# A graph kernel: the first stage's one-hot operands laid out four tiles innermost, its destinations only counted, and the in-degrees summed from slot records

## The chip, the cores and the metric

The kernel runs on one core of a Trainium2 chip. The metric is the device time of one execution in microseconds. A core has TensorE (PE, matmuls; PEld is its weight load), VectorE (DVE), ScalarE (ACT), GpSimd (POOL), SyncE (SP) and 16 DMA engines.

## The reference, cut to what matters

A graph of 6250 nodes (64 features) and 200,000 edges goes through four layers. Only the first forms weighted degrees; its `counts` are the input `edge_weight`:

```python
in_deg = jnp.maximum(jax.ops.segment_sum(counts, dst, num_segments=N), 1.0)
out_deg = jnp.maximum(jax.ops.segment_sum(counts, src, num_segments=N), 1.0)
...
w = counts * keep * jax.lax.rsqrt(out_deg[src] * in_deg[dst])
m_in = jax.ops.segment_sum(w[:, None] * h_s2d[src], dst, num_segments=N)
...
# second layer: the mean over the edges that arrive at a node
cnt = jax.ops.segment_sum(jnp.ones((e.shape[0],), e.dtype), col, num_segments=x.shape[0])
...
# fourth layer, three times
msg = x[src] * edge_atten
agg = jax.ops.segment_sum(msg, dst, num_segments=n)
```

The edges come sorted by destination. So the edges that arrive at a node stand in a row, from `first` (the count of all edges to nodes before it) on, `cnt` of them.

## The kernel before, in words

The program is a sequence of stages. Each is a block of its own: all engines start it together, and SP and POOL clear semaphores between two of them. The order is `prepare`, then seven stages of the first three layers (`nodes0`, `edges0`, `nodes1`, `edges1`, `nodes2`, `edges2`, `nodes3`), then `take_slots`, `scatter_rows` and `dense_layers` for the fourth layer. Within a stage the order on each engine is that of the code; the engines meet at semaphores.

**`prepare`** (lines 178 to 418) loads edges in columns of 128, one per partition, splits each node number into its low 7 bits (`lo`) and the rest (`hi`, 49 values), and cuts the weight into three bf16 parts that add up to it. Its loop (L318) goes over 98 supers of 16 tiles of 128 edges, with two sets of buffers. Per super VectorE makes, for w = 0 (sources) and w = 1 (destinations), the one-hots of `hi` over 49 columns (L323), those of `lo` over 128 columns (L327), and the products of the first with the three weight parts (L332). The tile is the innermost index of all of them: from one column to the next of the same tile it is 16 bf16 numbers, 32 bytes. TensorE adds up in PSUM, tile by tile: for sources the three weighted parts (L402, 147 columns), for destinations the plain one-hots and the three parts (L404, 196 columns). Behind the loop a tail on 128 x 49 numbers (L337 to L388) makes `cnt`, `first`, the index lists and the roots of both degrees. SP meanwhile zeroes `spread` and the accumulators in HBM and copies arrays (L241 to L253), and waits for all that at the stage's end.

**`take_slots`** (lines 2172 to 2226) fetches for each node the records of up to 64 edges, from `first` on. A record holds the source and the fourth layer's weight, two words. POOL issues 49 gathers (L2192), one for 128 nodes, and VectorE then makes five bf16 fields of them: `lo` and `hi` of the source and three parts of the weight, zero past `cnt` (L2205 to L2225). The gathers of `gather_ends` (L1084, used in three stages) fetch rows of 64 numbers in the same way, 256 bytes.

**`scatter_rows`** (lines 2229 to 2348) turns fields by TensorE and makes one-hots again on VectorE (L2322, L2326) and products (L2331), here with four tiles innermost: 4 bf16 numbers, 8 bytes, from column to column. Its matmuls (L2277) are of 98 columns. The node stages begin with a layernorm (L638: a sum over 3136 numbers in groups of 64). At the end the program reads `unsorted` and, where it is above zero (edges out of order, or more than 64 to a node), computes all again on a general path; with these inputs it does not.

Of the kernel before, what the change touches and what calls it, by code (L numbers as in the profile page):

```python
# [56 lines left out]
CAP = 64  # L57
LASTN = NODES - (NT - 1) * P
# [28 lines left out]
class Core:  # L87

    def __init__(self, nc, ctx):  # L90
# [21 lines left out]
        self.unsorted = sb("unsorted", [1, 1], I32)  # L112
        self.trash = sb("trash", [P, 1])
# [64 lines left out]
def prepare(c, x_in, src_cols, dst_cols, ew_cols, ew1_cols, dst_seq, dst_prev, src_rows, attr_g):  # L178
# [1981 lines left out]
class Slots:  # L2160

    def __init__(self, c, ctx):

        def sb(name, shape, dt):
            return ctx.enter_context(c.nc.sbuf_tensor("slots_" + name, shape, dt))

        self.fields = sb("fields", [P, FIELDS, NTP, CAP], BF16)
        self.ident = sb("ident", [P, P], BF16)
        self.values = sb("values", [P, P, UQ], BF16)

def take_slots(c, slots, recs):

    nc = c.nc
    ctx, sb, sem, sems = stage(c, "take_slots")
    fields = slots.fields
    with ctx:
        rec = sb("rec", [P, NT, 2 * CAP], I32)
        part = sb("part", [P, NT, CAP], I32)
        left = sb("left", [P, NT, CAP])  # L2180
        col_i = sb("col_i", [P, P], I32)
        slot = sb("slot", [P, CAP])
        made, step = sem("made"), sem("step")
        weight = rec[:, :, :].bitcast(F32).rearrange("p n (s k) -> p n s k", k=2)[:, :, :, 1]
        node = rec[:, :, :].rearrange("p n (s k) -> p n s k", k=2)[:, :, :, 0]
        block = ctx.enter_context(nc.Block())

        @block.gpsimd
        def _(g):
            g.iota(col_i[:, :], pattern=[[1, P]], base=0, channel_multiplier=0).then_inc(made, 1)  # L2190
            for t in range(NT):
                g.indirect_dma_start(rec[:, t, :], None, recs[:, :],  # L2192
                                     bass.IndirectOffsetOnAxis(ap=c.first_idx[:, t:t + 1], axis=0))\
                    .then_inc(c.gathered[0], 16)

        @block.vector
        def _(v):
            v.wait_ge(made, 1)
            v.tensor_copy(slots.values[:, :, :], bcast(col_i[:, :].unsqueeze(2), [P, P, UQ])).then_inc(step, 1)
            v.tensor_copy(slot[:, :], col_i[:, 0:CAP]).then_inc(step, 1)  # L2200
            v.tensor_copy(slots.ident[:, :], c.ident[:, :]).then_inc(step, 1)
            v.memset(fields[:, :, NT:NTP, :], 0.0).then_inc(step, 1)
            v.wait_ge(c.gathered[0], 16 * NT)
            v.wait_ge(step, 4)
            v.tensor_scalar(part[:, :, :], node, P - 1, None, ALU.bitwise_and).then_inc(step, 1)  # L2205
            v.wait_ge(step, 5)
            v.tensor_copy(fields[:, 0, 0:NT, :], part[:, :, :]).then_inc(step, 1)
            v.wait_ge(step, 6)
            v.tensor_scalar(part[:, :, :], node, 7, None, ALU.logical_shift_right).then_inc(step, 1)
            v.wait_ge(step, 7)  # L2210
            v.tensor_copy(fields[:, 1, 0:NT:2, :], part[:, 0:NT:2, :]).then_inc(step, 1)
# [8 lines left out]
            for j in range(PARTS - 1):  # L2220
                v.wait_ge(step, 12 + 2 * j)
                v.tensor_tensor(left[:, :, :], left[:, :, :], fields[:, 2 + j, 0:NT, :], ALU.subtract)\
                    .then_inc(step, 1)
                v.wait_ge(step, 13 + 2 * j)
                v.tensor_copy(fields[:, 3 + j, 0:NT, :], left[:, :, :]).then_inc(step, 1)  # L2225
    clear(c, sems)

# [375 lines left out]
```

## Time and profile before

| | |
|---|---|
| median of 3 runs | 13925.37 us (13915.72 to 13930.27) |
| the profiled execution's own time | 13906.89 us |
| its span | 13905.3 us |
| busy: PE, PEld, DVE | 8892.1, 5436.1, 6205.4 us |
| busy: ACT, POOL | 2043.7, 7536.8 us |
| the granted clock, mean | 0.911 |

The span is cut by stages: `prepare` ends near 1044 us, the edge stages take up to about 10800, `take_slots` runs from 10918 to 11008, `scatter_rows` and the dense layers follow. A busy share over the whole span therefore says little about `prepare`; the windows below are of single stretches. In the tables of lines, the time behind the bar is busy time in all and the mean of one in ns, then the engine's idle time ahead and what ended it. A matmul's own duration includes its drain, so the distance from one start to the next says what it costs in a row of them.

### The profile page before, as it was taken

How to read it: one execution, taken by the hardware profiler on the slowest of the kernel's cores; microseconds unless marked ns; L12 is line 12 of the kernel's file. 1: busy time of each engine (PE TensorE's matmuls, PEld its weight loads, DVE VectorE, ACT ScalarE, POOL GpSimd, SP SyncE). 2: the span in 40 equal slices, each digit the busy share in tenths (PEclk: the TensorE clock that was granted, in tenths of full speed). 3: DMA queues.
4: the chain of work that ended last, by engine and by line, in shares of the span. 5: the costliest groups of instructions: out<-in, count | busy, mean ns of one | idle time of the engine just before them, and what ended most of it. 6: DMA issues, size and time to landing. Idle time of an engine off the chain costs nothing. (4 is left out here: it accounts for less than half of the span.)

```text
span 13905.3 us, 136987 instructions
## 1 busy us (share of the span) xinstructions
PE 8892.1 (64%) x39626; PEld 5436.1 (39%) x39626; DVE 6205.4 (45%) x9292; ACT 2043.7 (15%) x3450; POOL 7536.8 (54%) x6600
## 2 busy tenths in 40 slices
PE   8994443444443444435887785666666388799999
PEld 4443333333333333333443343333333277734343
DVE  5554555555555555552222222555555488700000
ACT  0000000000000000001111111222222255500000
POOL 0006888888888888884777774777777300000000
PEclk9999999999999999997889986777777698899999
DMA  9004555555555555543444442555555233387876
GB/s 406 5 0 88 91 91 92 90 92 91 90 90 92 92 90 92 91 76 72 104 107 104 107 104 54 144 146 148 148 147 147 64 144 142 139 310 267 293 267 227
DMA packets 1941964, 1787.78 MB, mean 129 GB/s; under 512 B 971911, under 2 KB 1764074, under 8 KB 1914442
## 3 DMA queue, kind: packets, MB, share of 16 engines
q1 hardware_dynamic: 948186, 1257.70, 28.4%
q0 software_dynamic: 386880, 374.80, 16.0%
q10 hardware_dynamic: 606816, 154.16, 4.9%
q8 instruction: 55, 0.90, 0.0%
q14 instruction: 27, 0.22, 0.0%
HBM read 1290.69 MB, written 521.85 MB: 130 GB/s over the span
## 5 line engine op out<-in xcount | busy, mean ns | idle before, releaser
L879 POOL DMA_INDIRECT acc<-edges_to_acc,edges_acc_idx x1576 | 2496.5, 1584 | 486.2 <-issue 480.0
L1035 PE MATMUL psQ<-ident,edges_v_s 128*64 128x128 f32 x1568 | 405.3, 414 | 2828.8 <-issue 2828.8
L893 POOL DMA_INDIRECT edges_rows<-node_table,edges_idx x1568 | 1637.4, 1044 | 481.0 <-issue 454.2
L1743 POOL DMA_INDIRECT edges_rows<-node_table,edges_idx x1568 | 1620.7, 1034 | 492.1 <-issue 468.1
L1345 POOL DMA_INDIRECT edges_rows<-node_table,edges_idx x1568 | 1479.6, 944 | 604.1 <-issue 465.0
L1035 PEld LDWEIGHTS psQ<-ident,edges_v_s 128*64 128x64 f32 x1568 | 210.6, 159 | 3002.6 <-issue 2974.3
L1364 DVE TENSOR_TENSOR_SCAN edges_scn<-edges_flg,edges_scn,psP 64x512 f32<-64x512 bf16 x392 | 498.6, 1272 | 1462.6 <-PE psP L1401 1462.6
L2424 PE MATMUL psP<-dense_chunk,h 128*64 128x512 f32 x2058 | 1056.4, 595 | 31.7 <-DMA dense_chunk<-at 30.2
L2277 PE MATMUL psP<-scatter_hot_w,scatter_oh 128*128 128x98 bf16 x9600 | 913.9, 271 | 216.4 <-DVE scatter_hot_w L2331 216.4
L953 DVE TENSOR_TENSOR edges_act_in<-edges_rows,psP 128x256 f32<-128x256 f32 x392 | 165.0, 421 | 1849.7 <-DMA edges_rows<-node_table,edges_idx 1849.7
L2277 PEld LDWEIGHTS psP<-scatter_hot_w,scatter_oh 128*128 128x128 bf16 x9600 | 867.1, 118 | 261.5 <-issue 251.3
L1064 ACT COPY edges_to_acc<-psP 128x256 f32<-128x256 f32 x392 | 146.0, 372 | 4801.7 <-PE psP L1042 4079.9
L404 PE MATMUL psQ<-prepare_hot,prepare_oh 128*128 128x196 bf16 x1568 | 849.8, 542 | 0.0
L2426 PE MATMUL psP<-dense_chunk,h 128*64 128x384 f32 x2058 | 834.3, 487 | 0.0
L1447 DVE BATCH_NORM_STATS2 dense_bn_stats<-dense_mid 64x6 f32<-64x448 f32 (+1 forms) x42 | 24.0, 609 | 1644.4 <-ACT dense_mid L2459 1644.4
L402 PE MATMUL psQ<-prepare_hot,prepare_oh 128*128 128x147 bf16 x1568 | 713.4, 455 | 38.4 <-DVE prepare_hot L332 38.4
L1042 PEld LDWEIGHTS psP<-edges_v_d,edges_same 128*128 128x128 f32 x3136 | 717.3, 334 | 14.3
L1776 DVE TENSOR_TENSOR_SCAN edges_scn<-edges_flg,edges_scn,edges_msg 64x512 f32<-64x512 bf16 x392 | 500.6, 1277 | 472.8 <-ACT edges_msg L1859 472.8
L1042 PE MATMUL psP<-edges_v_d,edges_same 128*128 128x64 f32 x3136 | 708.6, 408 | 0.0
L2302 ACT COPY scatter_stag<-psP 128x784 f32<-128x784 f32 x400 | 632.1, 1580 | 491.5 <-PE psP L2277 491.5
L1807 PE MATMUL psP<-ident,edges_rows 128*128 128x128 f32 x1568 | 350.1, 364 | 542.3 <-DMA edges_rows<-node_table,edges_idx 541.7
L995 DVE TENSOR_TENSOR_SCAN edges_scn<-edges_flg,edges_scn,psQ 64x512 f32<-64x512 bf16 x392 | 498.7, 1272 | 329.3 <-PE psQ L1035 329.3
(275 smaller groups left out, 14627.8 us busy)
## 6 DMA issues: line engine op xcount, KB each, us to landing
dense_chunk<-at SPq DMA_DIRECT2D x147, 3136.0 KB, 10.8
edges_drow<-spread SPq DMA_DIRECT2D x784, 256.0 KB, 4.4
at<-scatter_stag SPq DMA_DIRECT2D x50, 3136.0 KB, 9.1
scans<-edges_outr ACTq DMA_DIRECT2D x294, 512.0 KB, 5.9
spread<-prepare_zeros SPq DMA_DIRECT2D x98, 1024.0 KB, 16.4
edges_srow<-src_rows SPq DMA_DIRECT2D x392, 256.0 KB, 3.6
edges_flg<-flags SPq DMA_DIRECT2D x784, 128.0 KB, 3.7
edges_rows<-node_table,edges_idx POOLq DMA_INDIRECT x4704
```

Of the source, the lines that this page charges most:

```text
L402: pe.matmul(out_bins, oh[0][k][:, :, t], hot[0][k][:, 1:1 + PARTS, :, t], start=False, stop=False, skip_group_check=True)
L404: mm = pe.matmul(in_bins, oh[1][k][:, :, t], hot[1][k][:, :, :, t], start=False, stop=False, skip_group_check=True)
L879: g.indirect_dma_start(c.acc[t][:, :], bass.IndirectOffsetOnAxis(ap=acc_idx[r][:, t:t + 1], axis=0), to_acc[r][:, t, :], None, compute_op= ...
L893: g.indirect_dma_start(rows[u][:, t, :], None, c.table[:, :], bass.IndirectOffsetOnAxis(ap=idx[k][:, col:col + 1], axis=0))\
L1035: mm = pe.transpose(ps_t[r][:, t * P:(t + 1) * P], v_s[r][:, t, :], c.ident[:, :])
L1042: mm = pe.matmul(ps_m[:, t * F:(t + 1) * F], same[r][:, t, :], v_d[r][:, t, :], start=True, stop=True)
L1345: g.indirect_dma_start(rows[u][:, t, :], None, c.table[:, :], bass.IndirectOffsetOnAxis(ap=idx[k][:, col:col + 1], axis=0))\
L1743: g.indirect_dma_start(rows[u][:, t, :], None, c.table[:, :], bass.IndirectOffsetOnAxis(ap=idx[k][:, col:col + 1], axis=0))\
L2277: mm = pe.matmul(ps_rows[r][:, t, 0:2 * NT], oh[u % 2][:, q, :, e], hot_w[u % 2][:, p, q, :, e], start=(p == 0), stop=(p == PARTS - 1))
L2302: a.copy(stag[half][:, :, :, t0:t0 + STEP].rearrange("p b n t -> p t b n"), ps_rows[h][:, :, 0:2 * NT].rearrange("p t (b n) -> p t b n", b ...
L2424: pe.matmul(ps_sum[n % 2][0], c.h[:, s, :], chunk[m % RING][:, 0:4, :, q, :], start=(s == 0), stop=False, skip_group_check=True)
L2426: mm = pe.matmul(ps_sum[n % 2][1], c.h[:, s, :], chunk[m % RING][:, 4:NB, :, q, :], start=(s == 0), stop=False, skip_group_check=True)
```

## The change

- `prepare` lays out the one-hots and products with four tiles innermost, `[4 groups, columns, 4 tiles]`, as `scatter_rows` does, and takes the table of column numbers from `slots.values`, which now lives from the start on.
- Destinations are only counted: L404's matmul has 49 columns, and VectorE makes no products for them. The three products for sources become three operations, one for each part.
- `take_slots` follows `prepare` directly. It holds the tail, which is written anew, with the first indices ahead of the rest. The gathers wait for them (`placed`).
- A record has three words: source, the fourth layer's weight, the first layer's weight. VectorE adds the latter up over a node's slots: this is the weighted in-degree. The comparison of slot number and count runs before the wait for the gathers.
- The old `prepare` stays as `prepare_general` for the general path. The load of `ew1` at the start is gone from the first path.

```diff
 CAP = 64
+RW = 3
 LASTN = NODES - (NT - 1) * P
...
+        self.fields = sb("fields", [P, FIELDS, NTP, CAP], BF16)
+        self.ident = sb("ident", [P, P], BF16)
+        self.values = sb("values", [P, P, UQ], BF16)
+        self.number = sb("number", [P, CAP], F32)
...
+def prepare(c, slots, x_in, src_cols, dst_cols, ew_cols, dst_seq, dst_prev, src_rows, attr_g):
...
+    TQ = ST // UQ
+    with ctx:
...
+        oh = [[sb(f"oh{w}{k}", [P, TQ, P, UQ], BF16) for k in range(2)] for w in range(2)]
+        hot = [[sb(f"hot{w}{k}", [P, (1 + PARTS, 1)[w], TQ, NT, UQ], BF16) for k in range(2)] for w in range(2)]
...
+
...
+            v.sem_inc(oh_made, LEAD)
+            with v.Fori(0, ITERS) as i:
+                for k in range(2):
+                    n = i * 2 + k
+
+                    def of(a):
+                        return a[:, bass.ds(n * ST, ST)].rearrange("p (q e) -> p q e", e=UQ).unsqueeze(2)
+
+                    v.wait_ge(binned, n - 1 + LEAD)
+                    for w in range(2):
+                        v.tensor_tensor(hot[w][k][:, 0, :, :, :],
+                                        bcast(slots.values[:, 0:NT, :].unsqueeze(1), [P, TQ, NT, UQ]),
+                                        bcast(of(hi[w]), [P, TQ, NT, UQ]), ALU.is_equal).then_inc(oh_made, 1)
+                    for w in range(2):
+                        v.tensor_tensor(oh[w][k][:, :, :, :],
+                                        bcast(slots.values[:, :, :].unsqueeze(1), [P, TQ, P, UQ]),
+                                        bcast(of(lo[w]), [P, TQ, P, UQ]), ALU.is_equal).then_inc(oh_made, 1)
+                    v.wait_ge(oh_made, n * 7 + 1 + LEAD)
+                    for p in range(PARTS):
+                        v.tensor_tensor(hot[0][k][:, 1 + p, :, :, :], hot[0][k][:, 0, :, :, :],
+                                        bcast(of(parts[:, p, :]), [P, TQ, NT, UQ]), ALU.mult).then_inc(oh_made, 1)
+
+        @block.tensor
+        def _(pe):
+            pe.sem_inc(binned, LEAD)
+            pe.wait_ge(cleared, 1)
+            pe.matmul(out_bins, zeros[:, 0:P], zeros[:, 0:PARTS * NT], start=True, stop=False,
+                      skip_group_check=True)
+            pe.matmul(in_bins, zeros[:, 0:P], zeros[:, 0:NT], start=True, stop=False, skip_group_check=True)
+            with pe.Fori(0, ITERS) as i:
+                for k in range(2):
+                    pe.wait_ge(oh_made, (i * 2 + k) * 7 + 7 + LEAD)
+                    for t in range(ST):
+                        q, e = t // UQ, t % UQ
+                        pe.matmul(out_bins, oh[0][k][:, q, :, e], hot[0][k][:, 1:1 + PARTS, q, :, e],
+                                  start=False, stop=False, skip_group_check=True)
+                        mm = pe.matmul(in_bins, oh[1][k][:, q, :, e], hot[1][k][:, 0, q, :, e],
+                                       start=False, stop=False, skip_group_check=True)
+                    mm.then_inc(binned, 1)
...
+def take_slots(c, slots, recs):
...
+        rec = sb("rec", [P, NT, RW * CAP], I32)
...
+        word = rec[:, :, :].rearrange("p n (s k) -> p n s k", k=RW)
+        number = rec[:, :, :].bitcast(F32).rearrange("p n (s k) -> p n s k", k=RW)
+        node, weight1, weight = word[:, :, :, 0], number[:, :, :, 1], number[:, :, :, 2]
+        out_bins = c.psQ[:, 0, 0:PARTS * NT]
...
+        @block.gpsimd
+        def _(g):
+            g.memset(ones[:, :], 1.0).then_inc(made, 1)
+            g.wait_ge(placed, 1)
+            for t in range(NT):
+                g.indirect_dma_start(rec[:, t, :], None, recs[:, :],
+                                     bass.IndirectOffsetOnAxis(ap=c.first_idx[:, t:t + 1], axis=0))\
+                    .then_inc(c.gathered[0], 16)
...
+        @block.vector
+        def _(v):
+            v.memset(over[:, :], 0.0).then_inc(falls, 1)
+            v.memset(fields[:, :, NT:NTP, :], 0.0)
+            v.tensor_scalar(far[:, :], c.trash[:, :], float(EP - NP), None, ALU.add).then_inc(made, 1)
+            v.tensor_copy(c.cnt[:, :], in_bins).then_inc(step, 1)
+            v.tensor_reduce(deg[:, 1, :], out_bins.rearrange("p (j n) -> p n j", j=PARTS), AX, ALU.add)\
+                .then_inc(added, 1)
...
+            v.tensor_reduce(over_sum[:, :], over[:, :], AX, ALU.add).then_inc(falls, 1)
+
+            v.memset(t2[:, :], 0.0).then_inc(slotted, 1)
...
+            v.tensor_tensor(c.first[:, :], t0[:, :], within, ALU.add).then_inc(slotted, 1)
+            v.wait_ge(slotted, 4)
+            v.tensor_copy(c.first_idx[:, :], c.first[:, :]).then_inc(placed, 1)
+
...
+            v.wait_ge(judged, 1)
+            v.tensor_copy(c.unsorted[:, :], all_falls).then_inc(judged, 1)
+
+            v.wait_ge(c.gathered[0], 16 * NT)
+            v.tensor_scalar(slot_i[:, :, :], node, P - 1, None, ALU.bitwise_and).then_inc(step, 1)
+            v.wait_ge(step, 14)
+            v.tensor_copy(fields[:, 0, 0:NT, :], slot_i[:, :, :]).then_inc(step, 1)
+            v.wait_ge(step, 15)
+            v.tensor_scalar(slot_i[:, :, :], node, 7, None, ALU.logical_shift_right).then_inc(step, 1)
+            v.tensor_tensor(slot_w[:, :, :], weight, slot_m[:, :, :], ALU.mult).then_inc(step, 1)
+            v.wait_ge(step, 17)
+            v.tensor_reduce(deg[:, 0, :], slot_w[:, :, :], AX, ALU.add).then_inc(step, 1)
+            v.wait_ge(step, 18)
+            v.wait_ge(added, 1)
+            v.tensor_scalar(deg[:, :, :], deg[:, :, :], 1.0, None, ALU.max).then_inc(step, 1)
...
+            v.tensor_tensor(slot_w[:, :, :], weight1, slot_m[:, :, :], ALU.mult).then_inc(step, 1)
+            v.wait_ge(step, 22)
+            v.tensor_copy(fields[:, 2, 0:NT, :], slot_w[:, :, :]).then_inc(step, 1)
+            for j in range(PARTS - 1):
+                v.wait_ge(step, 23 + 2 * j)
+                v.tensor_tensor(slot_w[:, :, :], slot_w[:, :, :], fields[:, 2 + j, 0:NT, :], ALU.subtract)\
+                    .then_inc(step, 1)
+                v.wait_ge(step, 24 + 2 * j)
+                v.tensor_copy(fields[:, 3 + j, 0:NT, :], slot_w[:, :, :]).then_inc(step, 1)
+            v.wait_ge(rooted, 1)
+            v.reciprocal(c.rs_in[:, :], deg[:, 0, :]).then_inc(step, 1)
+            v.reciprocal(c.rs_out[:, :], deg[:, 1, :]).then_inc(step, 1)
...
         w0, w1, w2, w3 = ({k[7:]: v for k, v in ins.items() if k.startswith(f"L{n}_gnn_")} for n in range(4))
         first = (ins["x"], ins["src_cols"], ins["dst_cols"], ins["ew_cols"], ins["ew1_cols"],
                  ins["dst_seq"], ins["dst_prev"], ins["src_rows"], ins["attr_g"])
-        prepare(c, *first)
-        graph_layers(c, ins, w0, w1, w2)
         with ExitStack() as held:
             slots = Slots(c, held)
+            prepare(c, slots, ins["x"], ins["src_cols"], ins["dst_cols"], ins["ew_cols"],
+                    ins["dst_seq"], ins["dst_prev"], ins["src_rows"], ins["attr_g"])
             take_slots(c, slots, ins["recs"])
+            graph_layers(c, ins, w0, w1, w2)
             scatter_rows(c, slots)
...
-    recs = np.zeros((EP + CAP, 2), np.int32)
+    recs = np.zeros((EP + CAP, RW), np.int32)
     recs[:EP, 0] = src
+    ew = padded(a.pop("edge_weight"), 0)
     recs[:EP, 1] = ew1.view(np.int32)
+    recs[:EP, 2] = ew.view(np.int32)
```

On VectorE, in the loop of `prepare`, one super before (`hot`: one-hots of `hi`, and products with `parts`; `oh`: one-hots of `lo`):

```order
L323 TENSOR_TENSOR prepare_hot<-prepare_columns,prepare_hi 128x784
L323 REGISTER_ALU
L323 TENSOR_TENSOR prepare_hot<-prepare_columns,prepare_hi 128x784
L327 REGISTER_ALU
L327 TENSOR_TENSOR prepare_oh<-prepare_columns,prepare_lo 128x2048
L327 REGISTER_ALU
L327 TENSOR_TENSOR prepare_oh<-prepare_columns,prepare_lo 128x2048
L331 ISA
L332 REGISTER_ALU
L332 TENSOR_TENSOR prepare_hot<-prepare_hot,prepare_parts 128x2352
L331 REGISTER_ALU
L332 TENSOR_TENSOR prepare_hot<-prepare_hot,prepare_parts 128x2352
```

and of the change, from the second `hot` of a super on:

```order
L314 TENSOR_TENSOR prepare_hot<-slots_values,prepare_hi 128x784
L318 REGISTER_ALU
L318 TENSOR_TENSOR prepare_oh<-slots_values,prepare_lo 128x2048
L318 REGISTER_ALU
L318 TENSOR_TENSOR prepare_oh<-slots_values,prepare_lo 128x2048
L321 ISA
L323 REGISTER_ALU
L323 TENSOR_TENSOR prepare_hot<-prepare_hot,prepare_parts 128x784
L323 ISA
L323 TENSOR_TENSOR prepare_hot<-prepare_hot,prepare_parts 128x784
L323 ISA
L323 TENSOR_TENSOR prepare_hot<-prepare_hot,prepare_parts 128x784
```

The order is the same; behind the one-hots stand three products of 784 numbers in place of two of 2352.

On POOL, the gathers of the records before, between `nodes3` and `scatter_rows`:

```order
L1084 DMA ends<-scans,end_idx 128x64 x49
L1875 UNCONDITIONAL_BRANCH
L151 UNCONDITIONAL_BRANCH
L155 ISA
L145 UNCONDITIONAL_BRANCH
L2188 UNCONDITIONAL_BRANCH
L2190 IOTA take_slots_col_i 128x128
L2192 DMA take_slots_rec<-in_recs,first_idx 128x128 x49
L2177 UNCONDITIONAL_BRANCH
```

and of the change, between `prepare` and `nodes0` (whose first POOL operation is the last row):

```order
L147 UNCONDITIONAL_BRANCH
L382 UNCONDITIONAL_BRANCH
L384 MEMSET take_slots_ones 128x128
L387 DMA take_slots_rec<-in_recs,first_idx 128x192 x49
L354 UNCONDITIONAL_BRANCH
L153 UNCONDITIONAL_BRANCH
L157 ISA
L147 UNCONDITIONAL_BRANCH
L1037 UNCONDITIONAL_BRANCH
L1039 MEMSET nodes_turned_sb 1x896
```

The 49 gathers keep their number, grow from 128 to 192 words and stand some ten milliseconds earlier, ahead of all of `nodes0`'s work.

## Rows read from the trace of the kernel before

**Rows 1.** Windows in the first stage: stretch, its length, busy time (count), clock, DMA.

```profile
core 0: us, PE busy (x) PEld busy (x) DVE busy (x) ACT busy (x) POOL busy (x), PEclk, DMA share, GB/s
400.00:600.00 200.00, 200.00 (x633) 93.53 (x632) 116.39 (x118) 0.00 (x0) 0.00 (x0) 1.00 0.00 0
...
350.00:360.00 10.00, 10.00 (x33) 4.60 (x32) 5.79 (x7) 0.00 (x0) 0.00 (x0) 1.00 0.17 73
```

**Rows 2.** Groups of instructions by line, 0 to 1300 us, shapes apart.

```profile
L404 PE MATMUL psQ<-prepare_hot,prepare_oh 128*128 128x196 bf16 x1568 | 849.8, 542 | 0.0
...
L327 DVE TENSOR_TENSOR prepare_oh<-prepare_columns,prepare_lo 128x2048 bf16<-128x2048 bf16 x196 | 230.6, 1218 | 0.0
L323 DVE TENSOR_TENSOR prepare_hot<-prepare_columns,prepare_hi 128x784 bf16<-128x784 bf16 x196 | 102.2, 563 | 408.2 <-PE psQ L404 407.8 <-DVE prepare_parts L313 0.5
```

**Rows 3.** Timeline of TensorE near 407 us: start, duration, engine, line, operation.

```profile
406.58 0.54 PE L404 MATMUL psQ<-prepare_hot,prepare_oh 128*128 128x196 bf16 x1
...
406.94 0.45 PE L402 MATMUL psQ<-prepare_hot,prepare_oh 128*128 128x147 bf16 x1
...
407.21 0.54 PE L404 MATMUL psQ<-prepare_hot,prepare_oh 128*128 128x196 bf16 x1
```

**Rows 4.** Timeline of the scatter stage, its first tiles.

```profile
11016.25 1.22 DVE L2322 TENSOR_TENSOR scatter_oh<-slots_values,scatter_turn 128x2048 bf16<-128x2048 bf16 x1
...
11016.47 4.57 PE L2277 MATMUL psP<-scatter_hot_w,scatter_oh 128*128 128x98 bf16 x48 [6.04 <-DVE scatter_hot_w L2331]
11017.38 0.97 DVE L2326 TENSOR_TENSOR scatter_hot<-slots_values,scatter_turn 128x1568 bf16<-128x1568 bf16 x1
11018.39 2.75 DVE L2331 TENSOR_TENSOR scatter_hot_w<-scatter_hot,scatter_turn 128x1568 bf16<-128x1568 bf16 x3
```

**Rows 5.** From the page's groups: the scatter stage's weight loads.

```profile
L2277 PEld LDWEIGHTS psP<-scatter_hot_w,scatter_oh 128*128 128x128 bf16 x9600 | 867.1, 118 | 261.5 <-issue 251.3
```

**Rows 6.** Timeline of VectorE from the loop's first operation on.

```profile
37.07 1.04 DVE L323 TENSOR_TENSOR prepare_hot<-prepare_columns,prepare_hi 128x784 bf16<-128x784 bf16 x2 [0.48 <-DVE prepare_parts L313]
38.03 2.35 DVE L327 TENSOR_TENSOR prepare_oh<-prepare_columns,prepare_lo 128x2048 bf16<-128x2048 bf16 x2
...
40.30 2.67 DVE L332 TENSOR_TENSOR prepare_hot<-prepare_hot,prepare_parts 128x2352 bf16<-128x2352 bf16 x2
...
42.89 1.03 DVE L323 TENSOR_TENSOR prepare_hot<-prepare_columns,prepare_hi 128x784 bf16<-128x784 bf16 x2
```

**Rows 7.** Timeline of the first stage's end: closing matmuls and the tail's last operation.

```profile
1037.10 0.67 PE L407 MATMUL psQ<-prepare_zeros 128*128 128x147 f32 x2
...
1037.56 0.86 PE L409 MATMUL psQ<-prepare_zeros 128*128 128x196 f32 x2
...
1043.65 0.41 DVE L388 RECIPROCAL rs_out<-prepare_deg 128x49 f32<-128x49 f32 x1
```

**Rows 8.** Timeline of the records' fetch: iota, first and last of 49 gathers, VectorE.

```profile
10918.48 0.23 POOL L2190 IOTA take_slots_col_i<- 128x128 int32 x1 [33.23 <-ACTq L2177]
...
10919.17 0.96 POOL L2192 DMA_INDIRECT take_slots_rec<-in_recs,first_idx  x1 [0.46 <-issue]
...
10979.11 0.95 POOL L2192 DMA_INDIRECT take_slots_rec<-in_recs,first_idx  x1 [0.30 <-issue]
10981.57 1.79 DVE L2205 TENSOR_SCALAR take_slots_part<-take_slots_rec 128x3136 int32<-128x3136 int32 x1 [61.97 <-DMA take_slots_rec<-in_recs,first_idx]
...
10988.86 3.42 DVE L2214 TENSOR_TENSOR take_slots_left<-take_slots_slot,cnt 128x3136 f32<-128x3136 f32 x1
...
11006.34 1.79 DVE L2225 CAST slots_fields<-take_slots_left 128x3136 bf16<-128x3136 f32 x1
```

**Rows 9.** Timeline of the first layernorm: a sum over 3136 numbers.

```profile
1045.80 3.42 DVE L638 TENSOR_REDUCE nodes_ln_mean<-x 128x49 f32<-128x3136 f32 x1
```

**Rows 10.** One line's instructions: gathers of 256 bytes, least, median and most ns.

```profile
L1084 POOL DMA_INDIRECT ends<-scans,end_idx x147: 940/944/3410, 6285.0 to 10884.3; - x147
```

**Rows 11.** From the page's groups: gathers of the last edge stage.

```profile
L1743 POOL DMA_INDIRECT edges_rows<-node_table,edges_idx x1568 | 1620.7, 1034 | 492.1 <-issue 468.1
```

**Rows 12.** Window over the first scatter matmuls, columns as in rows 1.

```profile
11016.40:11017.40 1.00, 0.93 (x11) 0.94 (x12) 1.00 (x2) 0.00 (x0) 0.00 (x0) 0.50 0.00 0
```

More of the change, by code:

```diff
@@ L112, in __init__ @@
         self.unsorted = sb("unsorted", [1, 1], I32)
+        self.fall_sum = sb("fall_sum", [P, 1])
         self.trash = sb("trash", [P, 1])
@@ L172, in stage, with __init__, sb @@
     return ctx, sb, sem, sems
-def prepare(c, x_in, src_cols, dst_cols, ew_cols, ew1_cols, dst_seq, dst_prev, src_rows, attr_g):
+class Slots:
+    def __init__(self, c, ctx):
+        def sb(name, shape, dt):
+            return ctx.enter_context(c.nc.sbuf_tensor("slots_" + name, shape, dt))
+        self.fields = sb("fields", [P, FIELDS, NTP, CAP], BF16)
+        self.ident = sb("ident", [P, P], BF16)
+        self.values = sb("values", [P, P, UQ], BF16)
+        self.number = sb("number", [P, CAP], F32)
@@ L179, in prepare, with prepare_general @@
+def prepare_general(c, x_in, src_cols, dst_cols, ew_cols, ew1_cols, dst_seq, dst_prev, src_rows, attr_g):
     nc = c.nc
@@ L2157, in layer_nodes @@
     clear(c, sems)
[L2160 to L2211, printed above, removed]
-            v.tensor_scalar(fields[:, 1, 1:NT:2, :], part[:, 1:NT:2, :], float(NT), None, ALU.add)\
-                .then_inc(step, 1)
-            v.tensor_tensor(left[:, :, :], bcast(slot[:, :].unsqueeze(1), [P, NT, CAP]),
-                            bcast(c.cnt[:, :].unsqueeze(2), [P, NT, CAP]), ALU.is_lt).then_inc(step, 1)
-            v.wait_ge(step, 10)
-            v.tensor_tensor(left[:, :, :], left[:, :, :], weight, ALU.mult).then_inc(step, 1)
-            v.wait_ge(step, 11)
-            v.tensor_copy(fields[:, 2, 0:NT, :], left[:, :, :]).then_inc(step, 1)
[L2220 to L2226, printed above, removed]
@@ L2543, in build @@
             c.round = "general_"
-            prepare(c, *first)
+            prepare_general(c, *first)
             sort_edges(c, ins["dst_cols"], ins["dst_seq"], ins["attr_rows"])
@@ L2584, in arrays @@
         dst_seq=dst.reshape(P, EC), dst_prev=prev.reshape(P, EC),
-        ew_cols=cols(padded(a.pop("edge_weight"), 0)),
+        ew_cols=cols(ew),
         ew1_cols=cols(ew1), recs=recs,
```

177 lines of the change are left out of this document (added).

## The prediction, made before the change was run

> **What bounds the kernel now.** I read the time by stretches first, to see whether the stage that the change touches is on the path and which engine fills it. In a 200 us stretch of the first stage TensorE is busy for all 200.00 us at a granted clock of 1.00 (the 2.4 GHz level), VectorE for 116.39, and no DMA runs; DMA is down to a share of 0.17 by 350 to 360 us [rows 1]. So neither the zero-fill nor the loads set the end of the stage: TensorE does. The groups of instructions say so from the other side: L323, VectorE's first operation of a super, has 408.2 us of idle time before it, 407.8 of them ended by TensorE's L404 [rows 2]. Nothing of a later stage can begin before this one ends, since stages are separate blocks. So each microsecond saved here is one off the span, until VectorE is late.
>
> Then TensorE's own starts, one after the other: L404 (196 columns) at 406.58, L402 (147) at 406.94, L404 at 407.21 [rows 3]. So 0.36 us go to 196 columns and 0.27 to 147, 1.84 ns per column in both: the time is in the columns that are streamed, and nothing fixed, weight load included, shows beside it. A pair takes 0.63 us, a super of 16 pairs 10.1, and 98 supers 994 us. Here neighbouring columns of an operand lie 16 tiles, 32 bytes, apart.
>
> **TensorE after the change.** The scatter stage already has the new layout: four tiles innermost, 8 bytes from column to column. There 48 matmuls of 98 columns take 4.57 us with a weight load before each [rows 4], at most 95 ns each, 0.97 ns per column. I price the new pair so: 147 + 49 = 196 columns at 0.97 is 191 ns, a super 16 x 191 = 3.05 us. The lower bound is no limit, as VectorE comes first (below). The upper bound is that a weight load of 118 ns [rows 5] is never covered: 143 + 48 + 2 x 118 = 427 ns a pair, 6.83 us a super. I take 3.05, because in [rows 4] loads of 118 ns do run behind matmuls at a pitch of 95. That needs less than 4.66 us to be off the path.
>
> **VectorE after the change.** Its unhindered pitches are in the first super, when nothing held it: two hot starts later (37.07 to 38.03) 0.96 us have gone, so 0.48 for 784 elements; two one-hots of 2048 take 2.27 (38.03 to 40.30); two products of 2352 take 2.59 (40.30 to 42.89); together 5.82 [rows 6]. Removed are the two products; added are three of 784. By these pitches (2.27/2 = 1.135 for 2048, 0.48 for 784: 0.518 ns per element plus 0.074) one of 784 costs 0.48, three 1.44. A super is 0.96 + 2.27 + 1.44 = 4.67 us. Whether the four-wide runs keep that rate is shown by the scatter stage: 1.22 us for 2048 elements and 0.97 for 1568 [rows 4], against a mean of 1.218 for 2048 in the old layout [rows 2]. So it is the same rate. An operation that reads what the one just before it wrote shows a little more there: 11017.38 to 11018.39 is 1.01 for 1568, where 0.518 x 1568 + 74 = 0.89. The new products read the first hot, written four operations earlier, so I count none of it; counted once a super it is 0.12 x 98 = 12 us, the upper end. It cannot be less than the pitches.
>
> So the bound changes to VectorE: 98 x 4.67 = 457.7 us from 37.07, where the first hot starts now [rows 6] (the small operations ahead of it that come and go stand under the wait for the loads or are worth under 0.1), to 494.8. TensorE then has the last super, 3.05, and the closing zero matmuls (1037.10 to 1038.42, 1.32 [rows 7], a little fewer columns now): 499.1 against 1038.42. **First stage: -539.3 us.** The zero-fill, over by 360 us, still lies under it with some 140 us to spare.
>
> **The slot records.** The fetch moves from ahead of the scatter stage to behind the first stage. It stood alone on the path there and does so here: 49 gathers from 10919.17 to 10979.11, 1.249 us apart, data at 10981.57, 62.4 us in which VectorE waits [rows 8]. The number of blocks stays equal (one boundary moves with the stage), so I set those off. Ahead of the gathers: VectorE now has the copy of the counts, two matmuls on it, the scan, two sums and the cast; by the same chain in the tail of before (all the small operations, 1038.42 to 1044.06, are 5.6 us [rows 7]) I take 3.0, against 0.7 before for POOL's iota (10918.48 to 10919.17 [rows 8]). What else the old tail held runs beside the gathers, as does the comparison with the counts (3.42, was behind them). Behind the gathers VectorE had 26.6 us (10981.57 to 11008.13 [rows 8]). That loses the comparison, 3.45, and gains a product with the weights, 3.45, a sum over 3136 elements, 3.45 by the layernorm's [rows 9], and small ones, 1.1 (L388, one of the two reciprocals, is 0.41 [rows 7]): 31.2. Sum of this part: before 5.6 + 0.7 + 62.4 + 26.6 = 95.3, after 3.0 + 62.4 + 31.2 = 96.6: **+1.3 us.**
>
> Two of these prices are not shown in the trace. A record row grows from 512 to 768 bytes per partition. Gathers of 256 bytes (L1084) take POOL 944 ns in the median [rows 10], as long as those of 512 in [rows 8]; so the issue sets the pitch, and I take no change. If bytes set it after all it is half as much again, 31 us; less than now it cannot be. The words of a field lie 12 bytes apart instead of 8: 1.79 us for 3136 integers means two a cycle with a step already [rows 8], so none; at the float pace, 3.42, the two integer operations cost 3.3 more.
>
> Beside gathers VectorE was idle before, and now works for about 6 us. In the last edge stage, where VectorE is busy much of the time, L1743 takes 1034 ns in the mean [rows 11] against 944 for L1084 alone: 0.09 for each of the five gathers concerned, 0.5 us. The Trainium skill's page "SBUF — State Buffer" (SBUF: two separate sides) says that a VectorE operation in a two-port mode shuts GpSimd out of the ports that it writes its descriptors through, for as long as it runs. By that rule up to those 6 us would be added, and the sum would be -532 instead of -538; the rows above give 0.5, and no row of before shows the case itself.
>
> **The sum.** -539.3 + 1.3 = -538.0. The profiled execution took 13906.89 us for a span of 13905.3, so 13369 on its terms. The median of the three runs, 13925.37, is 18.5 above it; on its terms the forecast is **13387 us**. With 12, 31 and 3.3 us of costs not shown, and some 10 us for runs that differ by 14 among themselves, the likeliest case alone reaches from 13370 to 13435.
>
> **Rivals.**
> - **TensorE stays the bound** (chance 0.04): a 49-column matmul of 48 ns covers no weight load, and the wait of 0.63 us a pair is replaced by 0.43. At 6.83 us a super the loop ends at 42 + 98 x 6.83 + 1.3 = 712.6 and the stage saves 325.8: 13601 us. For it: the cover per load halves from 95 to 48 on every second matmul. Against: loads of 118 ns already overlap one another at that pitch [rows 4 and 5].
> - **The clock falls** (0.02): TensorE would be busy some 65% instead of 100%, and at half pace a super takes 6.1 us: end at 642, 13530 us. Against: the 48 matmuls of [rows 4] began at a granted 0.50, the 1.2 GHz level, [rows 12], after 6.04 us of idling, and still took 4.57. The Trainium skill's page "TensorE: Matmul & The Clock Gate" (Back-to-back issue gap) gives N/1.2 ns for N columns at the low clock, an estimate of 123 ns for 147: under the 143 by the row, so the rule has the operand's step and not the clock as the limit, and agrees with the rows.
> - **VectorE loses its two elements per cycle** (0.02) in this nesting: 1.04 ns per element, 8016 elements and seven fixed parts make 8.85 us a super, the stage ends at 37 + 867 + 4 = 908 and saves 130: 13797 us. Only the rows of the scatter stage speak against it.
> - **Slower** (0.01): the change would not do what it says. The kernel repeats the whole graph on a general path when the sum of falls and of counts over 64 is above zero, and both are now formed in another block. From the first count above zero on, all from the first stage up to the records' fetch comes again, over 10.8 ms: some 24.3 ms. Against: the counts come from the same 49 one-hot columns, whole numbers, through the same three operations.
>
> The likeliest has 0.91. **Range:** 13350 to 13450 leaves out the four rivals, 0.09, and a little of its own case. What lies within 0.2%, 28 us, of the time before cannot be told from no change; all cases but the last are faster by more: faster 0.98, same 0.01, slower 0.01.
>
> **What would show it.** After the change VectorE should be busy nearly without a gap from 37 to 495 us, at 4.7 us a super, with the idle time before its first hot gone, and TensorE should now wait for VectorE's products, about 1.6 us in each super, with starts some 0.14 and 0.05 us apart in turn. The first gather of records should start near 504 us, with the pitch of 1.25 kept, and the block should last about 97 us. All stages behind should have the durations of before. I am wrong if TensorE's pairs take over 290 ns, if an idle time before the hots stays, if the 49 gathers take over 70 us, or if a later stage changes by more than a few microseconds.

## The result, and the profile after

The changed kernel takes **13384.01 us** in the median of 4 runs (13378.11 to 13389.56), the one before 13925.77 in 4 runs beside it: ratio 0.9614, 95% interval 0.9602 to 0.9627. Forecast were 13387 and a range of 13350 to 13450. The profiled execution took 13383.5 us, its span is 13381.8.

The first stage by windows (columns as in rows 1), and its groups of instructions (0 to 720 us, shapes apart):

```profile
200.00:300.00 100.00, 68.58 (x696) 59.95 (x697) 100.00 (x151) 0.00 (x0) 0.00 (x0) 0.56 1.01 424
400.00:500.00 100.00, 68.08 (x680) 59.64 (x680) 94.31 (x150) 1.28 (x1) 0.20 (x1) 0.57 0.00 0
```

```profile
L338 PE MATMUL psQ<-prepare_hot,prepare_oh 128*128 128x147 bf16 x1568 | 305.4, 318 | 182.2 <-DVE prepare_hot L323 182.2
...
L323 DVE TENSOR_TENSOR prepare_hot<-prepare_hot,prepare_parts 128x784 bf16<-128x784 bf16 x294 | 147.4, 550 | 0.0
L314 DVE TENSOR_TENSOR prepare_hot<-slots_values,prepare_hi 128x784 bf16<-128x784 bf16 x196 | 100.7, 550 | 0.5 <-DVE prepare_parts L300 0.5
```

The roles have changed hands. In [rows 1] TensorE had no gap and VectorE 116 of 200 us; now VectorE has none and TensorE 69 of 100. The 408 us that L323 of before waited for TensorE [rows 2] are 0.5 us ahead of L314, and TensorE waits 182 us for VectorE's products. One super on VectorE, and TensorE's starts in one:

```profile
302.33 1.03 DVE L314 TENSOR_TENSOR prepare_hot<-slots_values,prepare_hi 128x784 bf16<-128x784 bf16 x2
303.29 2.34 DVE L318 TENSOR_TENSOR prepare_oh<-slots_values,prepare_lo 128x2048 bf16<-128x2048 bf16 x2
305.56 1.50 DVE L323 TENSOR_TENSOR prepare_hot<-prepare_hot,prepare_parts 128x784 bf16<-128x784 bf16 x3
306.99 1.03 DVE L314 TENSOR_TENSOR prepare_hot<-slots_values,prepare_hi 128x784 bf16<-128x784 bf16 x2
```

```profile
299.84 0.32 PE L338 MATMUL psQ<-prepare_hot,prepare_oh 128*128 128x147 bf16 x1
299.98 0.23 PE L340 MATMUL psQ<-prepare_hot,prepare_oh 128*128 128x49 bf16 x1
300.03 0.32 PE L338 MATMUL psQ<-prepare_hot,prepare_oh 128*128 128x147 bf16 x1
```

From hot to hot it is 4.66 us (302.33 to 306.99), and a pair of matmuls starts 0.19 after the one before, where [rows 3] had 0.63. The closing zero matmuls end the stage, and the records follow (closing matmuls, gathers on POOL, VectorE beside and behind them):

```profile
496.95 0.50 PE L345 MATMUL psQ<-prepare_zeros 128*128 128x49 f32 x2
```

```profile
501.69 1.12 POOL L387 DMA_INDIRECT take_slots_rec<-in_recs,first_idx  x1 [2.78 <-DVE first_idx L422]
503.11 0.95 POOL L387 DMA_INDIRECT take_slots_rec<-in_recs,first_idx  x1 [0.30 <-issue]
504.36 3.51 POOL L387 DMA_INDIRECT take_slots_rec<-in_recs,first_idx  x1 [0.30 <-issue]
508.18 0.95 POOL L387 DMA_INDIRECT take_slots_rec<-in_recs,first_idx  x1 [0.30 <-issue]
```

```profile
503.63 3.42 DVE L443 TENSOR_TENSOR take_slots_slot_m<-slots_number,cnt 128x3136 f32<-128x3136 f32 x1
...
567.00 2.24 DVE L449 TENSOR_SCALAR take_slots_slot_i<-take_slots_rec 128x3136 int32<-128x3136 int32 x1 [59.89 <-DMA take_slots_rec<-in_recs,first_idx]
...
573.29 4.33 DVE L454 TENSOR_TENSOR take_slots_slot_w<-take_slots_rec,take_slots_slot_m 128x3136 f32<-128x3136 f32 x1
...
600.05 0.41 DVE L474 RECIPROCAL rs_out<-take_slots_deg 128x49 f32<-128x49 f32 x1
601.54 0.11 DVE L1051 MEMSET nodes_w<- 1x64 f32 x1 [1.08 <-PEq L147]
```

The stage ends at 497.45 in place of 1038.42: -541.0. VectorE begins the first node stage at 601.54 (1045.65 before): -444.1, so 96.9 us came in between; at the old place, ahead of the scatter stage, the lead grows by 90.4. Sum for the records: +6.5. The spans differ by 523.5 us; the 11 that are missing are lost in the last edge stage, 2108.9 us from its first gather to its last against 2097.4, whose code is the same. Such code varies: from the first gather of the first edge stage to the end, the same instructions took 12647.0 to 12675.9 us in ten profiled executions (this kernel and nine of those below). The one of before lies under all of them with 12639.4 (12729.8, less the 90.4 of the records).

### The profile page after: what moved, and what is told of

It is laid out like the page before. It is cut to its first block and busy times, and to the rows that moved or that the text cites. A ratio compares the mean times of both kernels' runs of the same rounds, so it can differ in the third digit from the quotient of the medians.

```text
span 13381.8 us, 137182 instructions
## 1 busy us (share of the span) xinstructions
PE 8211.1 (61%) x39626; PEld 5240.5 (39%) x39626; DVE 6090.5 (46%) x9390; ACT 2044.9 (15%) x3450; POOL 7549.7 (56%) x6599
## 5 line engine op out<-in xcount | busy, mean ns | idle before, releaser
L2139 PE MATMUL psQ<-edges_act,edges_w 128*64 128x512 f32 x784 | 593.5, 849 | 86.0 <-ACT edges_act L2167 84.7
```

The costliest lines, as they stand in the source:

```text
L2139: pe.matmul(ps_m[r], w2[:, :], act[r][:, :], start=True, stop=True).then_inc(mixed, 1)
```

## The experiments

The theory: before, TensorE's columns at a 32-byte step set the pitch of the stage; the change takes both the step and a quarter of the columns, and VectorE's operations set it now. Rivals: one of the two parts does it all; TensorE still sets the pitch; the records are longer for their bytes. Both operands of a matmul carry the step, and no run parts them. In the diffs `...` stands for code of no interest here.

**Layout alone**: the kernel before with the four-tile layout; destinations still get 196 columns and products. The shapes of the two buffers:

```diff
-oh = [P, P, ST]        hot = [P, 1 + PARTS, NT, ST]
+oh = [P, TQ, P, UQ]    hot = [P, 1 + PARTS, TQ, NT, UQ]
```

> The kernel before with the layout alone: four tiles innermost, both degrees still weighted in the first stage. My theory (the stage lasts as long as the slower of VectorE's operations and TensorE's columns, and a column costs 0.95 ns at a step of 8 bytes against 1.84 at 32): TensorE 343 columns, 0.33 us a pair, 5.2 us a super; VectorE two hots 0.95, two one-hots 2.27, six products of 784 at 0.48, 6.1 us a super, so VectorE bounds: the stage ends near 640 us, the time is 13527. Rival (the number of columns and products sets the time and the step nothing): no change, 13926.

Measured: 13521.91 (13517.41 to 13527.68), ratio 0.9715 (0.9699 to 0.9731). In its windows and VectorE's timeline:

```profile
200.00:300.00 100.00, 85.92 (x524) 62.23 (x523) 100.00 (x166) 0.00 (x0) 0.00 (x0) 0.73 1.01 425
```

```profile
304.81 1.03 DVE L328 TENSOR_TENSOR prepare_hot<-prepare_columns,prepare_hi 128x784 bf16<-128x784 bf16 x2
305.77 2.34 DVE L332 TENSOR_TENSOR prepare_oh<-prepare_columns,prepare_lo 128x2048 bf16<-128x2048 bf16 x2
308.04 2.94 DVE L338 TENSOR_TENSOR prepare_hot<-prepare_hot,prepare_parts 128x784 bf16<-128x784 bf16 x6
310.90 1.03 DVE L328 TENSOR_TENSOR prepare_hot<-prepare_columns,prepare_hi 128x784 bf16<-128x784 bf16 x2
```

VectorE bounds it, with six products in a super of 6.09 us (304.81 to 310.90).

**Count alone**: the changed kernel with the 32-byte step put back. The shapes again:

```diff
-oh = [P, TQ, P, UQ]    hot = [P, (1 + PARTS, 1)[w], TQ, NT, UQ]
+oh = [P, P, ST]        hot = [P, (1 + PARTS, 1)[w], NT, ST]
```

> The changed kernel with the old layout, 16 tiles innermost: only the counting and the records are left of the change. My theory: 196 columns at 1.84 ns are 0.36 us a pair, 5.8 us a super, TensorE bounds, the stage ends near 609 and the time is 13495. Rival 1 (the layout brings all): the stage as long as before, 13925. Rival 2 (VectorE's smaller work brings all): 13384, as the changed kernel.

Measured: 13511.03 (13503.25 to 13512.10), ratio 0.9706 (0.9690 to 0.9722). TensorE's starts and VectorE's wait:

```profile
300.02 0.28 PE L341 MATMUL psQ<-prepare_hot,prepare_oh 128*128 128x49 bf16 x1
300.13 0.46 PE L339 MATMUL psQ<-prepare_hot,prepare_oh 128*128 128x147 bf16 x1
300.40 0.28 PE L341 MATMUL psQ<-prepare_hot,prepare_oh 128*128 128x49 bf16 x1
```

```profile
602.03 1.04 DVE L316 TENSOR_TENSOR prepare_hot<-prepare_columns,prepare_hi 128x784 bf16<-128x784 bf16 x2 [1.24 <-PE psQ L341]
...
607.96 1.04 DVE L316 TENSOR_TENSOR prepare_hot<-prepare_columns,prepare_hi 128x784 bf16<-128x784 bf16 x2 [1.18 <-PE psQ L341]
```

Here TensorE bounds it, at 0.27 us for 147 columns as in [rows 3] and 5.93 us a super (602.03 to 607.96). With 5.8 expected, the stage ended at 626.6 and not near 609, and the kernel came out 16 us over the expected 13495. Each part alone is worth some 400 us (397 and 408 to the runs beside them), both together 542 and not 805: alone, each runs into the engine that the other relieves.

**No products** (the weighted out-degree is left out: VectorE doesn't form the products, TensorE multiplies zeros).

```diff
-for p in range(PARTS): v.tensor_tensor(hot[0][k][:, 1 + p, ...], hot[0][k][:, 0, ...], ..., ALU.mult)
```

> The changed kernel without the three products per super (their buffers hold zeros, so the weighted out-degree is left out). My theory, VectorE is the bound now: a super falls from 4.65 to 3.22 us, TensorE's 3.0 is just below, the stage ends near 358 instead of 497, some 140 us less: 13244; the zero-fill, over near 352, would be the next floor. Rival (TensorE with its weight loads is the bound): no change, 13384.

Measured: 13256.13 (13243.87 to 13262.71), ratio 0.9523 (0.9507 to 0.9539).

```profile
200.00:300.00 100.00, 94.47 (x959) 78.84 (x957) 97.65 (x120) 0.00 (x0) 0.00 (x0) 1.00 1.01 425
```

A super lasts 3.23 and 3.46 us in turn and both engines are nearly full; the stage ends at 370.6 where 358 was expected. TensorE's own pace, forecast at 3.05, lies just under that: it starts a pair every 0.187 us here, 2.99 for 16.

**The 49 columns twice**, the second time into an unused bank:

```diff
+pe.matmul(c.psP[:, 1, 0:NT], oh[1][k][:, q, :, e], hot[1][k][:, 0, q, :, e], start=True, stop=True, ...)
```

> The changed kernel with the 49-column matmul of each tile issued once more into spare PSUM: 16 more weight loads and matmuls a super. My theory: TensorE goes from 3.0 to 3.8 us a super, under VectorE's 4.65, no change: 13384 within 10. Rival (TensorE or its weight loads bound the stage): 98 x 0.75 us more, 13458.

Measured: 13383.48 (13380.61 to 13385.73), ratio 0.9616 (0.9600 to 0.9632). The added work fills a gap and costs nothing:

```profile
200.00:300.00 100.00, 85.11 (x1035) 77.78 (x1036) 100.00 (x152) 0.00 (x0) 0.00 (x0) 0.64 1.01 425
```

**All matmuls twice**: as above, and the 147 columns too.

```diff
+pe.matmul(c.psP[:, 2, 0:PARTS * NT], oh[0][k][:, q, :, e], hot[0][k][:, 1:1 + PARTS, q, :, e], start=True, stop=True, ...)
+pe.matmul(c.psP[:, 1, 0:NT], oh[1][k][:, q, :, e], hot[1][k][:, 0, q, :, e], start=True, stop=True, ...)
```

> The changed kernel with every matmul of the first stage issued twice (the second one into a PSUM bank that nothing reads). Theory: the pair of 0.19 us becomes 0.38 us, 16 of them 6.0 us per super, which is past VectorE's 4.66; TensorE bounds the stage, VectorE waits 1.4 us per super, the stage gains 98 x 1.36 = +133 us and the kernel takes 13517 us. The same run tells what the clock is worth: I expect the granted clock of the stage at 1.00 again and edges0 behind it perhaps at 1.00 too, with edges0 still 5070 us long within 3 us. Rival 1: the second matmuls are hidden as those of 49 columns were: 13384. Rival 2: the clock of edges0 matters, and a busy stage in front of it makes edges0 shorter by some us: under 13510.

Measured: 13530.78 (13515.07 to 13540.34), ratio 0.9721 (0.9706 to 0.9736). The first edge stage starts at 862.85 against 731.01, 131.8 later where 133 were forecast. TensorE is the bound at 0.37 us for two pairs, at a granted clock of 1.00:

```profile
200.00:300.00 100.00, 100.00 (x1072) 89.24 (x1070) 78.86 (x117) 0.00 (x0) 0.00 (x0) 1.00 1.01 424
```

The kernel as a whole came out 14 us over the expected 13517. In the profiled execution, 13540.34 us, the scatter stage alone is 21.5 us longer than in the changed kernel (1160.9 against 1139.4), with the same code. The granted clock of the first edge stage was 0.50 here too, where 1.00 had been thought possible, so the run doesn't tell what that clock is worth.

**Records of four words**:

```diff
-RW = 3
+RW = 4
```

> The changed kernel with slot records of four words (1024 bytes a gather in place of 768, the word behind the three unread), so that VectorE reads nodes and weights at a step of 16 bytes. Theory: a gather's pitch is set by its issue and by the 128 descriptors, not by its bytes: 1.25 us again and the 49 in 65 us (+- 1); the reads of nodes (2.24 us at 12 bytes, 1.79 at 8) and the products (4.33 against 3.43) cost what they do at 12 bytes or more, up to 16/8 of the 8-byte price. Rival: bytes set the pitch, x 1024/768, the 49 gathers take 83 to 87 us.

Measured: 13401.99 (one run). POOL and VectorE:

```profile
508.72 0.95 POOL L387 DMA_INDIRECT take_slots_rec<-in_recs,first_idx  x1 [0.30 <-issue]
```

```profile
566.49 2.94 DVE L449 TENSOR_SCALAR take_slots_slot_i<-take_slots_rec 128x3136 int32<-128x3136 int32 x1 [60.09 <-DMA take_slots_rec<-in_recs,first_idx]
...
574.15 5.70 DVE L454 TENSOR_TENSOR take_slots_slot_w<-take_slots_rec,take_slots_slot_m 128x3136 f32<-128x3136 f32 x1
```

A gather of 1024 bytes takes what one of 768 does, so the bytes don't set the pitch: the 49 last 65.5 us (500.98 to 566.49) as in the changed kernel (65.3). The step costs VectorE: 1.79, 2.24, 2.94 us for the integers and 3.43, 4.33, 5.70 for a product at 8, 12, 16 bytes. That is some 4 us of the 18 that this run lies above the changed kernel; the others a single run can't tell from the spread of executions.

**The comparison behind the gathers**: L443 moved behind the wait for them.

```diff
-v.tensor_tensor(slot_m[:, :, :], ..., ALU.is_lt)
 v.wait_ge(c.gathered[0], 16 * NT)
+v.tensor_tensor(slot_m[:, :, :], ..., ALU.is_lt)
```

> The changed kernel with the comparison of slot numbers (3.42 us on VectorE) put behind the wait for the gathers. Theory: a two-input float operation on VectorE holds the gather that is issued beside it; without it the third gather takes 0.95 us and not 3.51, the 49 gathers take 62.7 us and not 65.3, the part behind them 3.4 us more; the kernel is the same within 2 us. Rival: the third gather is long for another reason (the first descriptors, a queue): it takes 3.5 us again, and the part behind the gathers is 3.4 us longer without anything for it.

Measured: 13383.42 (one run). The third gather:

```profile
504.29 0.95 POOL L387 DMA_INDIRECT take_slots_rec<-in_recs,first_idx  x1 [0.30 <-issue]
```

It takes 0.95 again, so L443 had held it for 2.56 us. The 49 gathers now start within 60.3 us (501.61 to 561.89) and not 62.8, and the comparison takes its 3.4 behind them, as expected.

**The first layernorm beside the gathers**: moved from the node stage to ahead of the wait for the records.

```diff
+layernorm_relu(v, c, s, ln_step, 0, ln_rooted)
...
+v.tensor_tensor(c.x[:, :, :], c.x[:, :, :], c.h[:, :, :], ALU.add)
 v.wait_ge(c.gathered[0], 16 * NT)
```

> The changed kernel with the layernorm of the first node stage (a reduce, four operations with two float inputs, another reduce, the small ones, the addition to x: some 24 us of VectorE) moved in front of the wait for the 49 gathers, where VectorE stands idle for 60 us; nothing is left out. Theory of the held gather: each of the four or five two-input operations of 3.4 us holds one gather by about 2.6 us, the two reduces none: gathers +10 to +13 us, the node stage -24: 13384 - 12 = 13372 (13366 to 13378). Rival 1: any VectorE work costs the gathers what it lasts: no gain, 13384. Rival 2: the held gather was a single event: 13384 - 24 = 13360.

Measured: 13377.76 (13370.41 to 13380.28), ratio 0.9614 (0.9601 to 0.9627): 6 us less by the medians, an interval that doesn't part it from the changed kernel; by the profile the first edge stage starts 3.3 us earlier. Gathers, VectorE beside them, and TensorE's first wait in the node stage:

```profile
507.32 0.95 POOL L389 DMA_INDIRECT take_slots_rec<-in_recs,first_idx  x1 [0.30 <-issue]
...
511.08 3.02 POOL L389 DMA_INDIRECT take_slots_rec<-in_recs,first_idx  x1 [0.30 <-issue]
```

```profile
506.18 3.40 DVE L956 TENSOR_REDUCE take_slots_ln_mean<-x 128x49 f32<-128x3136 f32 x1
...
509.84 3.44 DVE L960 TENSOR_TENSOR h<-x,take_slots_ln_mean 128x3136 f32<-128x3136 f32 x1
```

```profile
616.10 1.67 PE L999 MATMUL psQ<-ident,nodes_rows 128*64 128x128 f32 x7 [116.39 <-DMA nodes_w<-in_L_gnn_b_d2s]
```

Beside the reduce a gather takes 0.95, beside each of the four operations with two inputs 3.02 to 3.86: together +9.4 us (10 to 13 forecast). The rest of the gain went where nobody had looked: the node stage is 12.0 us shorter (106.8 against 118.8) and not 24, since with the layernorm gone, the fetch of the node stage's weights, which had lain under it, became the wait.

**Three operations a super**: both hots, both one-hots and the three products in one operation each. Elements of an operation:

```diff
-hot[0], hot[1]: 784 each; oh[0], oh[1]: 2048 each; three products of 784
+hot: 1568; oh: 4096; prod: 2352
```

> The changed kernel with VectorE's seven operations per super made into three: both hot operands in one, both one-hot operands in one, the three products in one (the small operands are laid out super by super so that one access pattern covers them); TensorE's matmuls are the same in number and shape. Theory: VectorE bounds the stage, an operation costs a fixed part beside its elements. From the two sizes of comparison (2048 a lane 1.17 us apart, 784 a lane 0.515 us apart) that is 0.52 ns an element and 0.11 us of fixed part; products 0.50 us for 784. Four operations fewer at 0.07 to 0.11 us: super 4.655 -> 4.2 to 4.4 us, 98 supers -25 to -44, 13384 -> 13340 to 13359; VectorE without a gap, TensorE still waiting for it. Rival 1: the access pattern with one dimension more is slower an element, no gain or a loss (13384 or above). Rival 2: the fixed part is hidden when operations follow each other, no change: 13384.

Measured: 13364.24 (13354.47 to 13367.18), ratio 0.9601 (0.9588 to 0.9614).

```profile
299.74 0.97 DVE L316 TENSOR_TENSOR prepare_hot<-slots_values,prepare_hi 128x1568 bf16<-128x1568 bf16 x1
300.62 2.29 DVE L318 TENSOR_TENSOR prepare_oh<-slots_values,prepare_lo 128x4096 bf16<-128x4096 bf16 x1
302.82 1.38 DVE L321 TENSOR_TENSOR prepare_prod<-prepare_hot,prepare_parts 128x2352 bf16<-128x2352 bf16 x1
304.12 0.97 DVE L316 TENSOR_TENSOR prepare_hot<-slots_values,prepare_hi 128x1568 bf16<-128x1568 bf16 x1
```

The super is 4.38 us, the next stage starts 27.0 us earlier (VectorE at 471.82 against 498.79). Four operations fewer save 0.28 us, 0.07 each, as expected. By the medians it is 19.8 us under the changed kernel, short of the expected 25 to 44; the first edge stage starts 24.7 earlier (706.30), since the first block of the node stage waits 12.8 us for its scatter in place of 10.9. Why was not tried.

**With the weights ahead**: the last two together, and the node weights fetched beside the gathers.

```diff
 def take_slots(...):
...
+        @block.sync
...
+                sp.dma_start(w[0:F, k * F:(k + 1) * F], m).then_inc(weights, 16)
...
 def nodes0(...):
...
-                sp.dma_start(w[0:F, k * F:(k + 1) * F], m).then_inc(weights, 16)
```

> The three-operation kernel with the layernorm of the first node stage beside the gathers, as tried alone before (13378: -6 where -12 was expected), and with that stage's weights fetched beside the gathers too. Theory: what the layernorm alone lost is the weights' fetch, which the layernorm had covered: TensorE waited until 616.07 for their last DMA, 5.0 us after the first rows were staged at 610.96. With the fetch ahead TensorE starts 5 us earlier: this kernel is 6 + 5 = 11 us under the one with three operations alone (8 to 14), whatever that takes. Rival: the wait behind the layernorm is not the weights (or another takes its place): 6 us under it.

Measured: **13356.26** (13342.81 to 13359.65), ratio 0.9593 (0.9580 to 0.9606), the lowest of those that leave nothing out: 8.0 us under the three operations alone, the low end of the forecast. The two intervals overlap, so this rests on the profiles, which have 8.1 (first edge stage at 698.18 against 706.30). TensorE's wait now ends with POOL's fill, not with the weights:

```profile
586.36 1.68 PE L1012 MATMUL psQ<-ident,nodes_rows 128*64 128x128 f32 x7 [112.35 <-POOL nodes_turned_sb L1060]
```

## Why the prediction was right, and where it was not

- **TensorE's pair**: 191 ns forecast, 0.19 us measured, with weight loads of 117 to 127 ns before each matmul, covered also by 49 columns. That it is off the path is shown by the 49 columns doubled at no cost, and where it would decide by all of them doubled.
- **VectorE's super**: 4.67 forecast, 4.66 measured; the stage ended at 497.45 instead of 499.1, 98 supers at 0.015 us less. The products read the first hot with no added wait: the 12 us kept as an end did not come.
- **The records: the term that was mis-sized**, +1.3 forecast, +6.5 measured. The part ahead of the gathers was right (3.0: 498.71 to 501.69), and so was their size at no cost. Two bounds had been set aside. "VectorE beside gathers", put at 0.5 us and left out of the sum, was 2.6: the mean over L1743 [rows 11], 1034 ns, spread the cost over gathers that nothing holds (its median is 944, its longest 1928). The Trainium skill's page "SBUF — State Buffer" (SBUF: two separate sides) has a VectorE operation with two inputs in SBUF shut out a GpSimd operation that reads SBUF for the whole of its time; if a gather counts as one, all five such operations of 3.4 us tried beside the gathers agree (each held one gather, which ended 0.8 us after it), and the two reduces held none. And the step of 12 bytes, taken as free, cost 2.7: 0.45 on each of two integer reads and 0.9 on each of two products, where the forecast had thought only of the integers and put 3.3 on them as an end.
- **The profile's own time**: on its terms the forecast was 13369, and the profiled execution took 13383.5. Of the 14.6 us, 5.2 are the records, -1.7 the first stage, 11.5 the last edge stage, where before's profiled execution had been quick (2097.4 us; the eleven others have 2102.2 to 2113.0). So adding the 18.5 us between execution and median was a sound correction. That it came within 3 us is in part luck: by the records and the first stage the median should have been 3.5 us above 13387, and it lies 3.0 below; no run explains the 6.5 between, and the runs of this kernel differ by 11 among themselves.
- **A sign of being wrong came**: a later stage changed by more than a few microseconds, the last edge stage by 11.5. None of its code changed. With a single profile of before, whether the change lengthens it or that execution was quick stays open.
- **The rivals** fell: a pair takes 0.19 us, VectorE kept its rate (4.66 us a super) and nothing was repeated. The second rival, a falling clock, rested on a wrong reading: the 1.00 of [rows 1] is no measurement, and TensorE already ran at the 1.2 GHz level before (last section). Nothing in the sum hung on it, since the price of 8-byte columns came from matmuls that began at 0.50 [rows 12].

## What to carry to other kernels

Price a change for both engines of a producer and consumer: what one is relieved of counts only down to the pace of the other, so two edits worth 400 us each are worth 542 together. Before moving work under an idle stretch, look at what it had covered itself and at whether it has two inputs, since beside GpSimd's gathers that form cost 2.1 to 2.9 of its 3.4 us. An average over many operations of mixed forms bounds neither of them. A granted clock is to be checked against the duration of a known operation before anything is built on it.

## What the runs showed of the hardware

**The clock of before.** For one stretch of the first edge stage, before and after:

```profile
2757.00:3757.00 1000.00, 405.61 (x1858) 341.69 (x1857) 519.47 (x1101) 58.07 (x156) 811.22 (x618) 1.00 0.51 91
```

```profile
2757.00:3757.00 1000.00, 403.93 (x1848) 340.27 (x1848) 517.35 (x1097) 57.36 (x154) 811.66 (x618) 0.50 0.52 91
```

```profile
1038.82 0.63 PE L413 MATMUL psQ<-cnt,before 128*128 128x49 f32 x2 [0.40 <-DVE cnt L337]
```

```profile
499.34 0.63 PE L480 MATMUL psQ<-cnt,before 128*128 128x49 f32 x2 [1.89 <-DVE cnt L401]
```

```profile
372.45 0.39 PE L478 MATMUL psQ<-cnt,before 128*128 128x49 f32 x2 [1.89 <-DVE cnt L399]
```

And f32 matmuls of 128 columns: in the first edge stage before and after, and in the second one before, where the trace has records and most of the time is at 1.00 (least, median and most ns):

```profile
L1014 PE MATMUL psP<-ident,edges_drow x1568: 417/421/474, 1179.1 to 6230.3; 128*128 128x128 f32 x196
```

```profile
L1325 PE MATMUL psP<-ident,edges_drow x1568: 421/421/478, 735.3 to 5784.3; 128*128 128x128 f32 x196
```

```profile
L1389 PE MATMUL psP<-ident,edges_rows x3136: 272/275/583, 6490.5 to 8444.7; 128*128 128x128 f32 x196
```

So before's first stage ended, and its first edge stage ran throughout, at the lower level (1.2 GHz), as the latter does now. The mean clocks, 0.911 and 0.693, can't be compared, and the equal length of the first edge stage (5070.0 and 5068.1 us) says nothing of what the clock is worth.

**The step.** Columns 8 bytes apart take 0.95 ns each at either level: a pair of 196 columns starts every 187 ns (median) in the stretches of the changed kernel's first stage granted 0.50 and in those granted 1.00. Columns 32 bytes apart take 1.84, seen only in before and in "count alone", at the lower level: the f32 matmul of 147 columns that opens and closes the loop takes 453 ns at both ends in before, 453 and 450 in "count alone", and 288 at the close of the two runs that are at 1.00 there (no products, all matmuls twice). At the lower level both steps were measured, so the clock is not what parts them; what 32 bytes cost at 2.4 GHz no run shows.
